# Laying out all 36 tiles of a two-layer transformer in one static plan, and weighing short pieces less

## The chip, the cores and the metric

The kernel runs on one core of one Trainium2 chip. The core has a matrix engine (TensorE, PE in the rows), a vector engine (VectorE, DVE), a scalar engine (ScalarE, ACT), GpSimd (POOL) and a sync engine (SyncE, SP). Each works through its own instructions strictly in the order in which they are written, and they wait for each other through semaphores. The metric is the device time of one execution in microseconds (us); lower is better.

## The reference

Four sequences of 1152 tokens (1024 image patches and 128 text tokens, 64 numbers each) go through two layers:

```python
h = tok(x)                      # 8x8 patches @ W + b + pos_embed
h = concat([h, table[x_txt]])   # 128 rows gathered by id
h = h + attn0(layernorm(h))     # full attention, one head, out / sqrt(64)
h = h + ffn0(layernorm(h))      # product-key memory, below
h = h + attn1(layernorm(h))     # causal attention, one head
h = h + ffn1(layernorm(h))      # 8 experts, top 2 by softmax gate

def ffn0(x):                    # 8 heads
    q = (x @ Wq) / 8
    # two lists of 64 keys per head: top 16 of each, their 256 sums, top 16 of these
    w, ind = product_key_top16(x, Wq_pk, pk_keys)       # softmax weights, row numbers
    k = sum_k(w * keys_table[ind]); v = sum_k(w * values_table[ind])
    return causal_attention(q, k, v) @ Wo               # over the 1152 tokens, per head
```

## The kernel before

A tile is 128 tokens. There are `BATCH` = 4 sequences of `NT` = 9 tiles, 36 tiles in all. Tile `i` of a sequence attends causally to `i + 1` blocks of 128 tokens, so the two causal attentions grow from one block to nine within a sequence and fall back to one at the next.

Each tile passes five chains, written as Python generators whose `yield`s part them into stages; every engine has its own version of each:

- `front`: patches to embedding, layer norm, q, k, v of the first attention.
- `select`: the first attention of the tile (all nine blocks), layer norm, scores against the keys, and on VectorE the two rounds of top 16. It ends with `row_i` (line 1348), the row numbers of the five sparse heads, and with the weights `row_w` (ScalarE line 1010, VectorE lines 1359 to 1361).
- `gather`: GpSimd issues 80 indirect DMAs per tile (line 636) into a ring of three slots; ScalarE weights the rows (line 1027), VectorE adds them up into `kv` (lines 1379, 1380) and frees the slot. `fetch` stands in the planner for GpSimd's part.
- `lookup`: the other three heads read their whole table, streamed by SyncE: 24 rounds of 16 matmuls into `lifted_ps` (lines 797, 799), an exponential on ScalarE (line 1048) and 4 matmuls into `found_ps` (line 774).
- `heads`: the causal attention of the eight memory heads, one head after the other. It begins with `kT` (ScalarE line 1069), takes each head through scores, maximum, exponential, transposes, product and `cx` (line 1427), and ends with the addition to `h` (line 1452).
- `tail`: the second layer of the tile, to the output `outt` (line 1511). `front` tiles of the next sequence and the `tail` of a tile are joined into one chain, `late`.

The chains run as a pipeline. In step `s` stand `select` of tile `s + 3`, `gather` and `lookup` of tile `s + 1`, `heads` of tile `s`, `tail` of tile `s - 1`. The order of the stages on each engine is set before the program is built, by `plan` (line 151): a list scheduler with a cost in us for each stage and engine (`SELECT`, `LOOKUP`, `heads_stages` and so on). It keeps for each stage `rest`, the longest planned path from it to the end of what is planned, and takes of the stages that could start by then the one with the greatest `rest` less `BRIEF` times its own length:

```python
        soon = min(max(t, free[nodes[x][2]]) for x, t in ready.items())
        x = max((x for x, t in ready.items() if max(t, free[nodes[x][2]]) <= soon + SLACK), key=lambda x: rest[x] - BRIEF * nodes[x][3])
```

`BRIEF` is 100, so a piece of 0.7 us stands before one of 4.1 us unless the latter's path is 340 us longer.

`all_steps` (line 223) asks for three plans: the filling (steps -3 to 0: `select` of tiles 0 to 3, `gather` and `lookup` of tiles 0 and 1, `heads` of tile 0), nine steps that are the body of a loop over the sequences and run three times (line 283), and nine steps for the last sequence. A plan knows nothing of the next: each engine writes out one wholly before the other begins. GpSimd and SyncE don't take part: they run in tile order.

## Time and profile before

| | |
|---|---|
| device time, three runs | 5232.42, 5239.86, 5244.81 us; median 5239.86 |
| profiled execution: its own time, its span | 5249.23 us, 5247.2 us |
| busy share PE, DVE, ACT, POOL | 78%, 63%, 46%, 58% |
| mean granted TensorE clock | 0.805 of full |

The span runs from the first to the last instruction. VectorE waits some 0.1 to 0.3 us after most of its instructions for its own semaphore, so its busy share understates how full it is; a wait shown in brackets behind a row is what the engine stood idle before it. In the names tile 1.2 is tile 2 of sequence 1, both counted from 0. The steps of the loop's three passes and of the last plan meet near 1685, 2935 and 4186 us; the filling meets the first pass near 448 us.

### The profile page before, as it was taken

To read this page: it belongs to the slowest core of one execution; us is meant where nothing else is said; L and a number is where in the kernel's file an instruction comes from. 1 tells how busy PE (TensorE), PEld (TensorE's weight loads), DVE (VectorE), ACT (ScalarE), POOL (GpSimd) and SP (SyncE) were. 2 spreads that over 40 slices of the span, in tenths; PEclk is the share of its full clock that TensorE was granted. 3 is DMA by queue.
4 is the path that set the end of the run, shared out by engine and by line. 5 is a ranking of instruction groups with operands and counts; after the bars stand their busy time and mean duration, and the time that the engine had idled before them with its cause. 6 is when DMAs were issued, how large, how long until landed. Compare 5 with 4: busy or idle time off the path is not lost. (4 is left out here: it accounts for less than half of the span.)

```text
span 5247.2 us, 103637 instructions
## 1 busy us (share of the span) xinstructions
PE 4093.3 (78%) x31740; PEld 3461.6 (66%) x31740; DVE 3326.8 (63%) x13439; ACT 2408.0 (46%) x6341; POOL 3046.5 (58%) x2902
## 2 busy tenths in 40 slices
PE   3465888888885888888787688888788678888885
PEld 2464667666774767777676576766677467777764
DVE  3767666666666766666666666766666666767421
ACT  1343545444543545545454345544444355555531
POOL 1675767555556676566554677755555667775600
PEclk9777877888886878888888677788888688888855
DMA  1332333233332333333322233333333233333400
GB/s 25 86 97 70 98 92 94 82 86 77 88 86 56 94 94 95 85 89 87 80 83 76 72 95 92 97 83 88 75 81 88 58 100 101 107 95 93 98 5 1
DMA packets 262032, 426.45 MB, mean 81 GB/s; under 512 B 103904, under 2 KB 104480, under 8 KB 261472
## 3 DMA queue, kind: packets, MB, share of 16 engines
q1 hardware_dynamic: 164000, 229.42, 15.1%
q0 software_dynamic: 92288, 189.06, 15.0%
q8 instruction: 269, 4.41, 0.4%
q14 instruction: 291, 2.38, 0.2%
q10 hardware_dynamic: 5184, 1.18, 0.1%
HBM read 418.23 MB, written 1.18 MB: 80 GB/s over the span
## 5 line engine op out<-in xcount | busy, mean ns | idle before, releaser
L636 POOL DMA_INDIRECT rows<-kv_table,row_i x2880 | 3027.4, 1051 | 1929.0 <-POOLq L634 1066.0
L797 PE MATMUL lifted_ps<-part,spread 128*128 128x128 bf16 x10368 | 1003.0, 238 | 266.3 <-PEq L792 217.1
L774 PE MATMUL found_ps<-table,weight 128*128 128x128 f32 x6912 | 1078.6, 305 | 4.4 <-PEq L769 4.4
L797 PEld LDWEIGHTS lifted_ps<-part,spread 128*128 128x128 bf16 x10368 | 838.9, 109 | 324.4 <-issue 300.4
L1048 ACT ACTIVATE weight<-lifted_ps 128x512 f32<-128x512 f32 x864 | 513.4, 594 | 1111.8 <-ACTq L1047 1107.5
L774 PEld LDWEIGHTS found_ps<-table,weight 128*128 128x128 f32 x6912 | 958.8, 214 | 19.8 <-issue 9.6
L1027 ACT ACTIVATE rows<-rows,row_w 128x128 f32<-128x128 f32 x2880 | 875.0, 392 | 143.5 <-ACTq L1024 142.0
L799 PE MATMUL lifted_ps<-barred,closed 128*128 128x128 bf16 x3456 | 821.2, 238 | 0.0
L664 PE MATMUL heads_ps<-kT,qmT 64*128 64x512 f32 (+3 forms) x960 | 478.3, 613 | 95.0 <-PEq L826 51.0
L1379 DVE TENSOR_TENSOR rows<-rows 128x1024 f32<-128x1024 f32 x540 | 421.2, 780 | 148.5 <-DVEq L1375 94.2
L688 PE MATMUL heads_ps<-vm,heads_probsT 128*128 128x64 f32 x2880 | 442.6, 310 | 44.5 <-PEq L837 42.0
L688 PEld LDWEIGHTS heads_ps<-vm,heads_probsT 128*128 128x128 f32 x2880 | 416.5, 225 | 86.7 <-issue 86.4
L799 PEld LDWEIGHTS lifted_ps<-barred,closed 128*128 128x128 bf16 x3456 | 374.3, 108 | 0.0
L676 PE MATMUL heads_ps<-ident,heads_probs 128*128 128x128 f32 x1440 | 246.5, 310 | 139.4 <-PEq L673 139.1
L664 PEld LDWEIGHTS heads_ps<-kT,qmT 64*128 64x128 f32 x960 | 183.7, 220 | 232.4 <-issue 209.2
L1181 DVE TENSOR_REDUCE heads_nmax<-heads_ps 128x1 f32<-128x256 f32 (+8 forms) x288 | 236.1, 820 | 144.5 <-DVEq L1180 143.1
L1396 DVE TENSOR_TENSOR closed<-rank,reach 128x1024 bf16<-128x1024 uint16 x432 | 296.0, 686 | 48.2 <-DVEq L1394 46.7
L955 ACT ACTIVATE heads_probs<-heads_ps,heads_nmax 128x256 f32<-128x256 f32 (+8 forms) x288 | 226.9, 788 | 210.3 <-ACTq L954 209.3
L676 PEld LDWEIGHTS heads_ps<-ident,heads_probs 128*128 128x128 f32 x1440 | 188.9, 162 | 155.2 <-issue 152.7
L944 ACT ACTIVATE heads_probsT<-heads_ps 128x512 f32<-128x512 f32 (+3 forms) x480 | 215.0, 489 | 140.2 <-ACTq L962 135.5
L650 PE MATMUL select_ps<-ident,xn 128*64 128x128 f32 x144 | 45.6, 317 | 265.4 <-PEq L649 264.9
L1188 DVE RECIPROCAL heads_rinv<-heads_rsum 128x1 f32<-128x1 f32 x288 | 46.7, 162 | 269.6 <-DVEq L1187 269.3
(207 smaller groups left out, 5504.0 us busy)
## 6 DMA issues: line engine op xcount, KB each, us to landing
table<-slots SPq DMA_DIRECT2D x864, 256.0 KB
rows<-kv_table,row_i POOLq DMA_INDIRECT x2880
out<-outt ACTq DMA_DIRECT2D x36, 32.0 KB
patch<-x_in SPq DMA_DIRECT2D x64, 16.0 KB
w_s<-w SPq DMA_DIRECT2D x2, 256.0 KB, 4.3
posb<-pos SPq DMA_DIRECT2D x1, 256.0 KB, 3.0
b_s<-b SPq DMA_DIRECT2D x1, 256.0 KB, 5.0
keys_bd<-keysT SPq DMA_DIRECT2D x16, 8.0 KB, 1.8
```

The lines of the kernel that those rows point to most:

```text
L636: pool.indirect_dma_start(out=rows[:, q % RING, r, :], out_offset=None, in_=kv_table, in_offset=bass.IndirectOffsetOnAxis(ap=row_i[:, i % ...
L664: last = mm(t.ps[:, o + c:o + e], q, k[:, c:e], start=True, stop=not diag)
L676: last = nc.tensor.transpose(t.ps[:, o + j * P:o + (j + 1) * P], t.probs[:, j * P:(j + 1) * P], ident[:])
L688: last = mm(where[:, 0:D], t.probsT[:, j * P:(j + 1) * P], v(j), start=(j == 0), stop=(j == n - 1))
L774: last = mm(found[:, g * P:(g + 1) * P], weight[:, n % 2, m * P:(m + 1) * P], table[:, n % STREAM, m * P:(m + 1) * P], start=(c + m == 0), ...
L797: mm(o, s, part[:, w, g * P:(g + 1) * P], start=(w == 0), stop=False)
L799: last = mm(o, closed[:, half % 2, j:j + 2, :].rearrange("p e s -> p (e s)"), barred[:], start=False, stop=True)
L1027: last = nc.scalar.activation(row, row, ACT.Copy, scale=row_w[:, i % KEPT, g, r:r + 1])
L1048: nc.scalar.activation(weight[:, n % 2, :], lifted[:], ACT.Exp).then_inc(weight_ready, 1)
L1181: V.tensor_reduce(t.nmax[:, g % 2:g % 2 + 1], t.ps[:, o:o + n * P], AX.X, ALU.max, negate=True).then_inc(t.negmax_ready, 1)
L1379: step(V.tensor_tensor(slot[:, 0:n, :], slot[:, 0:n, :], slot[:, n:2 * n, :], ALU.add))
L1396: V.tensor_tensor(closed[:, n % 2, :, :].rearrange("p b (a t) -> p b a t", t=2), rank[:, k, g, half * (KEYS // HALVES):(half + 1) * (KEYS ...
```

## The change

`all_steps` loses the loop. One call of `steps` covers steps -3 to 36, so one plan holds all 36 tiles and every engine's program is written out straight; tile numbers run from 0 to 35 through the four sequences, and waits and addresses that were computed from the loop's register are constants. `BRIEF` goes from 100 to 30: the piece of 0.7 us now yields to one of 4.1 us whose path is 102 us longer. Which stages there are, their costs in the plan, and what waits for what between chains stay as they are, but for the links across the old edges, which are now in the plan. Line numbers after the change are 9 lower from line 287 on.

```diff
-BRIEF = 100
+BRIEF = 30
...
-def all_steps(name, engine, loaded, front, select, gather, lookup, heads, tail):
-    def steps(b, which, last=False):
+def all_steps(name, loaded, front, select, gather, lookup, heads, tail):
+    def steps(which):
...
-        def at(chain, t):
-            return chain(b + 1, t - NT) if t >= NT else chain(b, t)
         for s in which:
             t = s + LEAD
-            if not last or t < NT:
-                add('select', t, at(select, t), select_stages(t % NT), (0, ('select', t - 1), None),
+            if t < BATCH * NT:
+                add('select', t, select(t // NT, t % NT), select_stages(t % NT), (0, ('select', t - 1), None),
                     (0, ('late', s - 1), None), (MARKED, ('gather', t - KEPT), None),
                     (MARKED, ('lookup', t - KEPT), None))
...
             if s > 0:
-                late.append(tail(b, s - 1))
-                times += tail_stages(s)
...
+                b, step = (s - 1) // NT, (s - 1) % NT + 1
+                fronts = FRONT_TILES.get(step, ()) if b + 1 < BATCH else ()
+                late = [front(b + 1, i) for i in fronts] + [tail(b, step - 1)]
...
-    steps(0, range(-LEAD, 1), last=True)
-    with engine.Fori(0, BATCH - 1) as b:
-        steps(b, range(1, NT + 1))
-    steps(BATCH - 1, range(1, NT + 1), last=True)
+    steps(range(-LEAD, BATCH * NT + 1))
```

How instructions moved is seen in three places. The first is TensorE's program at the end of the loop's body, before: `heads_ps` is the memory attention of the pass's last step, `cx` its result, `lifted_ps` the `lookup` of the next pass's second tile.

```order
L664 MATMUL heads_ps<-kT,qmT 128x128
L666 MATMUL heads_ps<-causal,ident_h 128x128
L676 MATMUL heads_ps<-ident,heads_probs 128x128
L688 MATMUL heads_ps<-vm,heads_probsT 128x64
L676 MATMUL heads_ps<-ident,heads_probs 128x128
L688 MATMUL heads_ps<-vm,heads_probsT 128x64
L865 MATMUL heads_ps<-ident,cx 128x128 x4
L871 MATMUL heads_ps<-wo_s,cx 128x64 x4
L283 REGISTER_ALU
L283 COMPARE_AND_BRANCH
L758 MATMUL lifted_ps<-ident,above 128x128 x3
```

After the change, TensorE at the end of the same memory attention (tile 18, the first of the third sequence):

```order
L765 MATMUL found_ps<-table,weight 128x128 x4
L679 MATMUL heads_ps<-vm,heads_probsT 128x64
L749 MATMUL lifted_ps<-ident,above 128x128 x3
L655 MATMUL select_ps<-both_qk0 128x512 x2
L655 MATMUL select_ps<-both_qk0 128x128
L667 MATMUL heads_ps<-ident,heads_probs 128x128
L679 MATMUL heads_ps<-vm,heads_probsT 128x64
L667 MATMUL select_ps<-ident,select_probs 128x128 x9
L856 MATMUL heads_ps<-ident,cx 128x128 x4
L788 MATMUL lifted_ps<-part,spread 128x128 x3
L790 MATMUL lifted_ps<-barred,closed 128x128
```

Before, no matmul of a `lookup` stands among the last heads; the next `lookup` begins behind the branch. After, the `lookup` of tile 19 runs to its end beside these heads and that of tile 20 has begun.

The second place is ScalarE at the end of the filling, before: `sims` and `row_w` belong to `select` of tile 3, `kT` opens `heads` of tile 1.

```order
L944 ACTIVATE xn2T<-select_ps 64x128
L944 ACTIVATE qpkT<-select_ps 128x512
L944 ACTIVATE sims<-select_ps 128x1024
L1010 ACTIVATE row_w<-fin_v 128x128
L283 UNCONDITIONAL_BRANCH
L944 ACTIVATE part<-lifted_ps 128x384
L1069 ACTIVATE kT<-heads_ps 128x4x128
```

And after the change, from the same `qpkT`:

```order
L935 ACTIVATE qpkT<-select_ps 128x512
L1039 ACTIVATE weight<-lifted_ps 128x512
L1060 ACTIVATE kT<-heads_ps 128x4x128
L935 ACTIVATE vm<-kv 128x512
L935 ACTIVATE qmT<-heads_ps 128x512
L935 ACTIVATE sims<-select_ps 128x1024
L946 ACTIVATE heads_probs,heads_rsum<-heads_ps,heads_nmax 128x256
```

`heads` of tile 1 and `lookup` of tile 2 no longer stand behind the last step of `select` of tile 3; `row_w` of tile 3 comes 42 rows after `sims` instead of one.

The third is VectorE where the last tile's rows are chosen (`row_i`), before: `cx` is one head's result of tile 33, `outt` the output of tile 31.

```order
L1427 TENSOR_SCALAR cx<-heads_ps,heads_rinv 128x64
L1396 TENSOR_TENSOR closed<-rank,reach 128x1024
L1343 TENSOR_TENSOR work<-work 128x2000
L1345 TENSOR_TENSOR work<-work 128x960
L1347 TENSOR_REDUCE row_f<-work 128x80
L1348 TENSOR_TENSOR row_i<-row_f,head_off 128x80
L1504 TENSOR_TENSOR select_probs<-select_ps,b2_s 128x512
L1506 TENSOR_TENSOR select_probs<-select_probs,gate 128x512
```

And after the change:

```order
L1370 TENSOR_TENSOR rows<-rows 128x256
L1371 TENSOR_TENSOR kv<-rows 128x2x64
L1334 TENSOR_TENSOR work<-work 128x2000
L1336 TENSOR_TENSOR work<-work 128x960
L1338 TENSOR_REDUCE row_f<-work 128x80
L1339 TENSOR_TENSOR row_i<-row_f,head_off 128x80
L1172 TENSOR_REDUCE heads_nmax<-heads_ps 128x1
L1344 COPY w_sum<-fin_v 128x8
L1345 TENSOR_TENSOR fin_v<-fin_v,w_sum 128x128
```

From `row_i` to the end of tile 33's heads (`h<-heads_ps,h`) stand seven `cx` rows before and two after. So it is through the whole program: of the 18 `row_i` that are written out before, 16 have six to eight `cx` rows left to the next end of heads; of the 36 after, 30 have none to four, four more stand just behind that end, and two come before any heads.

## Rows read from the trace of the kernel before

**Rows 1.** The page's first part: busy us, share of the span, instructions.

```profile
PE 4093.3 (78%) x31740; PEld 3461.6 (66%) x31740; DVE 3326.8 (63%) x13439; ACT 2408.0 (46%) x6341; POOL 3046.5 (58%) x2902
```

**Rows 2.** Stretches: window, us, busy us of each engine (instructions), granted clock, DMA, GB/s.

```profile
370.00:450.00 80.00, 20.71 (x72) 15.05 (x71) 53.08 (x264) 12.57 (x33) 59.86 (x57) 0.55 0.20 53
450.00:1575.00 1125.00, 938.95 (x7582) 800.78 (x7583) 751.73 (x3010) 560.37 (x1462) 668.48 (x640) 0.84 0.34 88
1575.00:1725.00 150.00, 95.94 (x586) 79.19 (x586) 90.05 (x382) 56.75 (x165) 85.13 (x80) 0.64 0.21 57
1725.00:2825.00 1100.00, 918.89 (x7359) 783.23 (x7358) 740.07 (x2977) 544.48 (x1421) 671.29 (x640) 0.84 0.33 89
2825.00:2975.00 150.00, 96.00 (x585) 79.18 (x584) 90.66 (x385) 56.39 (x164) 85.74 (x81) 0.64 0.21 57
2975.00:4075.00 1100.00, 911.02 (x7334) 776.39 (x7334) 738.15 (x2971) 544.16 (x1420) 671.21 (x640) 0.84 0.33 88
4075.00:4225.00 150.00, 97.86 (x667) 80.14 (x665) 95.22 (x411) 58.63 (x168) 90.15 (x86) 0.68 0.23 62
```

**Rows 3.** Timeline of ScalarE at the end of the filling: start, us, what [idle before it].

```profile
395.54 1.02 ACT L944 ACTIVATE sims<-select_ps 128x1024 f32<-128x1024 f32 x1 [3.71 <-ACTq L1003]
447.70 0.31 ACT L1010 ACTIVATE row_w<-fin_v 128x128 f32<-128x128 f32 x1 [51.13 <-ACTq L1009]
...
448.32 0.59 ACT L1069 ACTIVATE kT<-heads_ps 128x512 f32<-128x512 f32 x1
```

**Rows 4.** Timeline of TensorE at the first meeting of two passes.

```profile
1656.80 0.45 PE L676 MATMUL heads_ps<-ident,heads_probs 128*128 128x128 f32 x1 [4.91 <-PEq L673]
...
1672.10 1.94 PE L871 MATMUL heads_ps<-wo_s,cx 128*128 128x64 f32 x8 [0.86 <-PEq L869]
1685.62 0.88 PE L758 MATMUL lifted_ps<-ident,above 128*128 128x128 f32 x3 [11.58 <-PEq L756]
```

**Rows 5.** The loop's own instructions, line 283: count, ns min/median/max, first and last start.

```profile
L283 PEldq COMPARE_BRANCH  x3: 83/3595/3656, 1681.8 to 4182.7; - x3
```

**Rows 6.** Waits of VectorE, `select` and `tail` contexts: us in total, times, longest.

```profile
DVE select_rinv L1188 <- DVEq L1187: 243.7, 62, 10.0
```

**Rows 7.** Timeline, last tile: rows chosen, first gather, `kv` added up, heads 34 end, 35 begin.

```profile
4845.96 0.24 DVE L1348 TENSOR_TENSOR row_i<-row_f,head_off 128x80 uint32<-128x80 f32 x1
...
4867.91 0.94 POOL L636 DMA_INDIRECT rows<-kv_table,row_i  x1 [0.30 <-issue]
...
5004.68 0.29 DVE L1380 TENSOR_TENSOR kv<-rows 128x128 f32<-128x128 f32 x1
...
5048.68 0.22 DVE L1452 TENSOR_TENSOR h<-heads_ps,h 128x64 f32<-128x64 f32 x1 [4.19 <-DVEq L1451]
...
5052.57 0.60 ACT L1069 ACTIVATE kT<-heads_ps 128x512 f32<-128x512 f32 x1 [6.12 <-ACTq L1068]
```

**Rows 8.** Timeline, tile 0: rows chosen, and `kv` added up.

```profile
159.61 0.24 DVE L1348 TENSOR_TENSOR row_i<-row_f,head_off 128x80 uint32<-128x80 f32 x1
...
279.70 0.29 DVE L1380 TENSOR_TENSOR kv<-rows 128x128 f32<-128x128 f32 x1
```

**Rows 9.** Timeline, tiles 1.0 to 1.2 and 1.7: `kT` opens heads, `h` ends them.

```profile
1586.70 0.60 ACT L1069 ACTIVATE kT<-heads_ps 128x512 f32<-128x512 f32 x1 [2.26 <-ACTq L1068]
...
1681.04 0.22 DVE L1452 TENSOR_TENSOR h<-heads_ps,h 128x64 f32 x1 [0.26 <-DVEq L1451]
...
1690.12 0.59 ACT L1069 ACTIVATE kT<-heads_ps 128x512 f32<-128x512 f32 x1
...
1801.73 0.22 DVE L1452 TENSOR_TENSOR h<-heads_ps,h 128x64 f32 x1 [0.62 <-DVEq L1451]
...
1822.46 0.60 ACT L1069 ACTIVATE kT<-heads_ps 128x512 f32<-128x512 f32 x1 [1.83 <-ACTq L1068]
...
1924.76 0.23 DVE L1452 TENSOR_TENSOR h<-heads_ps,h 128x64 f32 x1 [0.36 <-DVEq L1451]
...
2428.27 0.29 DVE L1380 TENSOR_TENSOR kv<-rows 128x128 f32<-128x128 f32 x1
...
2511.24 0.59 ACT L1069 ACTIVATE kT<-heads_ps 128x512 f32<-128x512 f32 x1
```

More of the change, by code:

```diff
@@ L242, in steps @@
             t = s + 1
-            if t >= 0 and (not last or t < NT):
+            if 0 <= t < BATCH * NT:
                 add('fetch', t, iter(FETCH), FETCH, (0, ('fetch', t - 1), None), (0, ('select', t), None),
                     *((g, ('gather', t - (g < RING)), 3 * ((g - RING) % SPARSE) + 2) for g in range(SPARSE)))
-                add('gather', t, at(gather, t), GATHER, (0, ('gather', t - 1), None), (2, ('heads', t - 1), 0),
+                add('gather', t, gather(t // NT, t % NT), GATHER, (0, ('gather', t - 1), None), (2, ('heads', t - 1), 0),
                     *((3 * g, ('fetch', t), g) for g in range(SPARSE)))
-                add('lookup', t, at(lookup, t), LOOKUP, (0, ('lookup', t - 1), None), (0, ('select', t), None),
+                add('lookup', t, lookup(t // NT, t % NT), LOOKUP, (0, ('lookup', t - 1), None), (0, ('select', t), None),
                     (len(LOOKUP) - 1, ('heads', t - 1), 0))
             t = s
-            if t >= 0 and (not last or t < NT):
-                add('heads', t, at(heads, t), heads_stages(t % NT + 1), (0, ('heads', t - 1), None),
+            if 0 <= t < BATCH * NT:
+                add('heads', t, heads(t // NT, t % NT), heads_stages(t % NT + 1), (0, ('heads', t - 1), None),
                     (0, ('gather', t), None), (0, ('lookup', t), None))
-            late, times = [], []
-            if not last and s in FRONT_TILES:
-                late += [front(b + 1, i) for i in FRONT_TILES[s]]
-                times += FRONT * len(late)
             if s > 0:
-                late.append(tail(b, s - 1))
-                times += tail_stages(s)
-            if late:
-                add('late', s, chain_of(*late), times, (0, ('late', s - 1), None), (0, ('select', s + LEAD), SELECT_PSUM),
-                    (len(times) - len(tail_stages(s)), ('heads', s - 1), None))
+                b, step = (s - 1) // NT, (s - 1) % NT + 1
+                fronts = FRONT_TILES.get(step, ()) if b + 1 < BATCH else ()
+                late = [front(b + 1, i) for i in fronts] + [tail(b, step - 1)]
+                add('late', s, chain_of(*late), FRONT * len(fronts) + tail_stages(step), (0, ('late', s - 1), None),
+                    (0, ('select', s + LEAD), SELECT_PSUM),
+                    (len(FRONT) * len(fronts), ('heads', s - 1), None))
         spot = {key: n for n, key in enumerate(made)}
@@ L937, in loaded @@
                 pe.wait_ge(keys_loaded, 16 * 2 * HEADS)
-            all_steps('pe', pe, loaded, front, select, lambda _b, _i: iter(GATHER), lookup, heads, tail)
+            all_steps('pe', loaded, front, select, lambda _b, _i: iter(GATHER), lookup, heads, tail)
         @block.scalar
@@ L1141, in loaded @@
                 act.sem_inc(bq8_ready, -1)
-            all_steps('act', act, loaded, front, select, gather, lookup, heads, tail)
+            all_steps('act', loaded, front, select, gather, lookup, heads, tail)
             act.wait_ge(out_stored, 16)
@@ L1541, in loaded @@
                 dve.sem_inc(w_loaded_dve, -1)
-            all_steps('dve', dve, loaded, front, select, gather, lookup, heads, tail)
+            all_steps('dve', loaded, front, select, gather, lookup, heads, tail)
 def kernel(**inputs):
```

## The prediction, made before the changed kernel had run

> **What bounds the kernel.** I read the busy shares first, then the stretches, then the timelines at the places where one plan ends. No engine is full: TensorE 78%, VectorE 63%, GpSimd 58%, ScalarE 46% [rows 1]. The stretches show how the idle time lies. In three long ones, inside the loop's passes, TensorE is busy 938.95 of 1125, 918.89 of 1100 and 911.02 of 1100 us, or 83% each time, and VectorE 67%; its many small waits for its own semaphore stand beside that, so both are nearly as full as their fixed orders let them be. At the meetings of two plans both fall: TensorE to 95.94, 96.00 and 97.86 of 150 us (64 to 65%), VectorE to 90.05, 90.66 and 95.22 (60 to 63%), and at the end of the filling TensorE to 20.71 of 80 us (26%), while VectorE keeps 53.08 (66%) [rows 2].
>
> The timelines say why. ScalarE copies the scores of tile 3 at 395.54, and its next instruction in order wants the last result of that tile's `select`: it stands idle 51.13 us, and behind it in the order are `kT` and with it all heads of tile 1 [rows 3]. At the first meeting TensorE has only heads of one block left, each 0.45 us behind a wait of 4.91 us, then 11.58 us of nothing before the first matmul of a `lookup` [rows 4]. The order does that: no `lookup` row stands among them, though it could run.
>
> **Part by part, 1: the three meetings.** With one plan the rows of `lookup` stand among the last heads. What that is worth I bound from both sides by making up each engine's busy time at its rate in the long stretches. For TensorE (0.833): 95.94 + 96.00 + 97.86 = 289.8 us is work for 348 us, and 450 were spent: 102 us. For VectorE (0.671): 90.05 + 90.66 + 95.22 = 275.9 is work for 411 us: 39 us. Where VectorE is the engine in need, TensorE's idle time costs nothing, and at the meeting VectorE does a whole `select`. The 39 us are therefore the safer end. But tiles of eight or nine blocks want TensorE and those of one or two want VectorE, and they lie on the two sides of the meeting, so mixing them serves both. I take 60, nearer VectorE's bound; the branch is in these windows (below).
>
> **2: the filling.** By TensorE, 20.71 us of busy time is worth 25 us, so 55 of 80 are lost; by VectorE 53.08 is worth 79, so 1 is lost [rows 2]. Heads 1 and `lookup` 2 can start up to 51 us earlier [rows 3], but VectorE must still do `select` 3 and then 4. I take 20.
>
> **3: the end.** The last tile's rows are chosen at 4845.96; its gathers begin only at 4867.91, 22 us late, because GpSimd is still at the tile before. `kv` is added up at 5004.97, and heads 35 begin at 5052.57, 48 us later, because heads 34 end at 5048.68 [rows 7]. The new order has two `cx` rows left of tile 33 at `row_i` instead of seven, so heads 34 should end before the gathers do. Bounds: 0 (the heads that went ahead only made `select` later) and 70. I take 25.
>
> **4: the loop itself.** The branch on TensorE took 3.595 and 3.656 us when taken and 0.083 when not [rows 5]; 7 us in all, inside the windows of part 1. The register operations for `h` and for the waits on gathered rows I cost at 1 us: they are few and stand beside waits. The Trainium skill ("Runtime: NRT & Kernel Launch", section Instruction fetch mechanics) says that straight code is streamed in blocks and that a taken branch out of the fetched window stalls; the trace agrees, 3.6 against 0.083 us. By that rule alone the change would give 7 us, no more.
>
> **5: the order inside the passes**, with `BRIEF` at 30 and the whole future in `rest`. All instructions are the same, so only waits can change. The trace of before doesn't show the new order. VectorE waited 62 times, 243.7 us in all, for the context of `select` or `tail` [rows 6], 6.8 us per tile; a third of that better or worse is 80 us over 36 tiles, and I keep 80 on both sides and take 0. Moved against each other are above all `select` and `heads`: after the change a tile's rows are chosen when none to four heads of two tiles earlier are left, before with six to eight. `select` runs half a tile less ahead. What has to fit into the rest is the gather. On a free machine it takes 279.99 - 159.61 = 120 us from chosen rows to `kv` [rows 8]; in tile 1.7 before, `kv` was ready at 2428.56 and heads began at 2511.24, 83 us of slack [rows 9]. That slack shrinks by four to five heads, of 12 to 14 us each in the short tiles (94 and 112 us for eight, rows 9) and more in the long ones, to a third or less. I cost the shorter lead at nothing where the heads of a tile last more than 120 us; where they don't, it is the slower rival below.
>
> **Sum.** 60 + 20 + 25 + 1 = 106 us. The profiled execution took 5249.23 us, so it becomes 5143; the median of the runs, 5239.86, is 0.9982 of it, which gives 5134. The bounds of parts 1 to 4 are 41 and 228 us: 5199 and 5012.
>
> **Rivals.**
> *VectorE alone decides.* Then only its idle time at the meetings comes back, 39 + 1 + 1 = 41 us: 5199. For it: ScalarE and TensorE both wait for VectorE's `select` there [rows 3]. Against it: TensorE is busy 83% in between, and with waits for handovers hardly has room.
>
> *TensorE alone decides.* Then all its lost time comes back: 102 + 55 + 25 = 182 us, 5058. For it: TensorE has the highest share of all engines in the long stretches. A part of it has a mechanism of its own, the clock. At the meetings the granted clock is 0.64, 0.64 and 0.68 against 0.84, and 0.55 in the filling [rows 2]: TensorE waits for short pieces and falls to the lower of its levels, 1.2 GHz. At 0.84 the 289.8 us would be some 225 and the 20.71 us 14, so up to 72 us more of TensorE's time are at stake beside its idle time, which would make 4986, the far edge of this case. The Trainium skill ("TensorE: Matmul & The Clock Gate", section Why this matters for your kernels) says that idle gaps between bursts take the clock down; by that rule the trace agrees. Against it: this helps only where TensorE is the one that is waited for.
>
> *The spent lead (slower).* Heads of tile t wait for its rows, since these are chosen only as heads t-1 begin. Heads of one and two blocks lasted 94 us (1586.70 to 1681.04) and 112 (1690.12 to 1801.73), those of three blocks 102 (1822.46 to 1924.76) [rows 9]; against 120 us for the gather that is up to 26 + 8 + 18 = 52 us for a sequence, 208 for four, if no lead is left, and the heads still to go give back some 12 us each. It decides against the change once it eats the 106 us, half of the full price, or 2.9 us in each of 36 tiles. At three quarters of its price, 156 us, the time is 5290. For it: tile 1.2's heads already began late, at 1822.46, 21 us after those of 1.1 ended [rows 9]. Against it: the plan counts gathers at 100 us a tile and most heads rows last longer.
>
> *Nothing.* The new order loses inside the passes (part 5) what the meetings give: 5240.
>
> **Chances.** A time within 0.2% (10 us) of before counts as the same, which is about what can be told. The forecast, 5095 to 5190: 0.48. VectorE alone, 5190 to 5225: 0.17. TensorE alone and the clock, 4986 to 5095: 0.16. Nothing: 0.05. The spent lead: 0.14. So faster 0.81, same 0.05, slower 0.14. The range for 8 in 10 goes from 5040, which leaves out the outermost of TensorE's case, to 5280, which takes in most of the slower one; by itself the forecast's range is 5095 to 5190.
>
> **What would show it.** Right: no stretch of 150 us anywhere between 450 and 4800 us in which TensorE is under 75% busy or its clock under 0.7; ScalarE's wait of 51 us for `row_w` gone and `kT` of tile 1 near 400 us; the branch rows gone; `kT` of the last tile within 10 us of its last `kv`; counts of all instructions but the loop's unchanged, VectorE's busy time within 1%. Wrong: long stretches with VectorE under 65% busy, and `kT` coming more than 5 us behind the end of the heads before it in many tiles, with the last `kv` or the last `found_ps` just ahead of it: then the lead was too short. A total over 5230 with full meetings means that part 5 was worth less than nothing.

## The result, and the profile after

The kernel after takes 5197.49 us (median of 6 runs, 5183.19 to 5207.96) against 5235.35 us for the kernel before in the same runs: a ratio of 0.9924, 95% interval 0.9903 to 0.9945. It is faster by 38 us. The forecast was 5134, a gain of 106; the time lies outside the forecast's own range (5095 to 5190), inside its range for 8 in 10, and at that of the rival "VectorE alone decides" (5199). The profiled execution took 5193.17 us, 56 less than the one before. The two profiles differ by more than the medians do, so terms read from the two profiles have to add up to 56 us and not to 38.

The page's first part, engine by engine as in [rows 1], and then the same stretches as in [rows 2], with the same columns:

```profile
PE 4147.1 (80%) x31740; PEld 3497.5 (67%) x31740; DVE 3324.5 (64%) x13439; ACT 2414.7 (47%) x6341; POOL 2905.1 (56%) x2902
```

```profile
370.00:450.00 80.00, 66.69 (x552) 57.14 (x550) 49.94 (x278) 36.36 (x96) 60.79 (x64) 0.82 0.37 103
450.00:1575.00 1125.00, 924.28 (x7229) 781.52 (x7228) 757.62 (x3017) 558.01 (x1469) 666.73 (x666) 0.83 0.33 86
1575.00:1725.00 150.00, 118.65 (x899) 102.78 (x900) 100.89 (x387) 66.60 (x185) 86.00 (x86) 0.80 0.32 88
1725.00:2825.00 1100.00, 906.87 (x7130) 766.06 (x7129) 745.80 (x3002) 543.52 (x1420) 641.71 (x646) 0.83 0.32 86
2825.00:2975.00 150.00, 124.92 (x901) 106.44 (x899) 91.97 (x382) 66.27 (x180) 90.41 (x93) 0.75 0.30 83
2975.00:4075.00 1100.00, 907.29 (x7112) 767.34 (x7112) 742.34 (x2994) 539.80 (x1412) 633.39 (x639) 0.83 0.32 85
4075.00:4225.00 150.00, 128.61 (x927) 109.68 (x927) 92.39 (x395) 72.08 (x197) 93.27 (x94) 0.75 0.32 88
```

The change did to TensorE what was said. At the three meetings it is busy 118.65, 124.92 and 128.61 us of 150, 82 us more in all than in [rows 2]; at the filling's end 66.69 of 80 instead of 20.71. VectorE gained next to nothing there: 100.89, 91.97 and 92.39 against 90.05, 90.66 and 95.22, 9.3 us in all, and 3.1 less at the filling's end. Even these 9.3 us are less than such windows can tell, since they are fixed in time and the work in them is not: the kernel below that has VectorE's order of before, without the loop, already shows 290.9 us there, 15.0 more. In the long stretches it is the other way: TensorE does less in each than before (30 us less over the three), VectorE 16 us more. TensorE's work has been spread out, and the pace is nearly as it was: what the meetings gained on TensorE the stretches beside them lost in part.

The stretches between are better followed by milestones. In us: the end of `heads` (last `h`), and the choice of the rows (`row_i`), of the named tiles.

| | heads 0.3 | heads 0.8 | heads 1.8 | heads 2.8 | heads 3.8 | rows 1.0 | rows 2.0 | rows 3.0 | rows 3.8 |
|---|---|---|---|---|---|---|---|---|---|
| before | 819 | 1583 | 2832 | 4084 | 5199 | 1301 | 2549 | 3798 | 4846 |
| after | 753 | 1510 | 2739 | 3976 | 5143 | 1309 | 2542 | 3774 | 4820 |

The heads ran 66 us ahead from the filling on and 108 ahead at the third meeting. `select` was 8 us behind, then 7, 24 and 26 ahead. The heads are work that was pulled forward; `select` is what the end waits for. In the last sequence the heads gave 52 of their 108 us back.

ScalarE at the end of the filling, after (timeline; it answers to [rows 3]). The 51 us wait is gone, and `kT` of tile 1 comes 50 us earlier:

```profile
395.72 0.60 ACT L1039 ACTIVATE weight<-lifted_ps 128x512 f32<-128x512 f32 x1 [1.22 <-ACTq L1038]
398.58 0.60 ACT L1060 ACTIVATE kT<-heads_ps 128x512 f32<-128x512 f32 x1 [2.26 <-ACTq L1059]
```

The last tile, after (timelines of VectorE, GpSimd and ScalarE; they answer to [rows 7]). The rows are chosen 26 us earlier, and the first gather follows in 1 us instead of 22:

```profile
4819.65 0.24 DVE L1339 TENSOR_TENSOR row_i<-row_f,head_off 128x80 uint32<-128x80 f32 x1
...
4820.80 0.95 POOL L627 DMA_INDIRECT rows<-kv_table,row_i  x1 [12.33 <-POOLq L625]
...
4956.27 0.29 DVE L1371 TENSOR_TENSOR kv<-rows 128x128 f32<-128x128 f32 x1
...
4981.09 0.23 DVE L1443 TENSOR_TENSOR h<-heads_ps,h 128x64 f32<-128x64 f32 x1 [4.84 <-DVEq L1442]
...
4986.90 0.60 ACT L1060 ACTIVATE kT<-heads_ps 128x512 f32<-128x512 f32 x1 [6.95 <-ACTq L1059]
```

From chosen rows to `kT` it is 167 us instead of 207, but `kT` comes 30 us behind the last `kv`: heads 34 end at 4981.

Where VectorE waits (groups of waits: us in total, times, longest), the kernel before and then the one after; `select_rinv` of before is [rows 6]:

```profile
DVE heads_rinv L1188 <- DVEq L1187: 269.3, 166, 13.8
...
DVE heads_nmax L1181 <- DVEq L1180: 143.1, 123, 9.2
```

```profile
DVE heads_nmax L1172 <- DVEq L1171: 269.5, 161, 10.2
DVE heads_rinv L1179 <- DVEq L1178: 200.6, 151, 14.1
DVE select_rinv L1179 <- DVEq L1178: 162.4, 64, 8.8
DVE select_nmax L1172 <- DVEq L1171: 98.7, 51, 11.4
DVE rows L1370 <- DVEq L1366: 75.1, 54, 6.9
```

Two kinds of wait fell, by 81 us (`select_rinv`) and 69 (`heads_rinv`), and one rose by 126: the maximum of a head's scores. Nearly all of the rise is at the first head of a tile: over the 36 tiles VectorE waits there 157 us, before 21 (each a sum of the idle time in front of the first `heads_nmax` of a tile, where it is over 0.5 us). One of them, in VectorE's timeline after:

```profile
4577.83 0.29 DVE L1371 TENSOR_TENSOR kv<-rows 128x128 f32<-128x128 f32 x1
...
4582.39 0.68 DVE L1387 TENSOR_TENSOR closed<-rank,reach 128x1024 bf16<-128x1024 uint16 x1
4589.01 0.96 DVE L1172 TENSOR_REDUCE heads_nmax<-heads_ps 128x1 f32<-128x768 f32 x1 [5.94 <-DVEq L1171]
```

The last `kv` of the tile is added at 4577.83, and 11 us later in the order stands the maximum of scores that must first be made from it. VectorE idles 5.94 us. Before, half of the tiles had 60 us or more between the two; after, half have under 21.

**An account of VectorE.** From the first `row_i` to the last (36 tiles), all its instructions in the trace add up to a busy time, small gaps of up to 0.5 us (its own handovers) and waits over 0.5 us. Behind the last `row_i` comes the drain. In us:

| kernel | busy | small gaps | waits | drain | end | end less waits and drain |
|---|---|---|---|---|---|---|
| before | 3140 | 795 | 752 | 399 | 5245 | 4094 |
| after | 3142 | 796 | 722 | 370 | 5189 | 4097 |
| five plans, `BRIEF` 30 | 3143 | 794 | 657 | 359 | 5113 | 4097 |
| one plan, `BRIEF` 100 | 3158 | 802 | 805 | 329 | 5253 | 4119 |
| five plans, `BRIEF` 10 | 3145 | 787 | 806 | 374 | 5273 | 4093 |

The last column stays within 26 us here, and within 41 with the kept lead below (4078). That is no more than book-keeping, since every order has the same instructions: it says where on VectorE the difference between two orders lies, in the waits and the drain, and not that VectorE sets the pace. This change took 30 us from the waits and 29 from the drain.

### The profile page after: what moved, and what is told of

Same layout as the page of the kernel before. It is cut to its first block and busy times, and to the rows that moved or that the text cites. A ratio compares the mean times of both kernels' runs of the same rounds, so it can differ in the third digit from the quotient of the medians.

```text
span 5191.2 us, 103449 instructions
## 1 busy us (share of the span) xinstructions
PE 4147.1 (80%) x31740; PEld 3497.5 (67%) x31740; DVE 3324.5 (64%) x13439; ACT 2414.7 (47%) x6341; POOL 2905.1 (56%) x2902
## 5 line engine op out<-in xcount | busy, mean ns | idle before, releaser
L627 POOL DMA_INDIRECT rows<-kv_table,row_i x2880 | 2886.0, 1002 | 2014.5 <-POOLq L625 1168.4
L788 PE MATMUL lifted_ps<-part,spread 128*128 128x128 bf16 x10368 | 978.3, 234 | 128.9 <-PEq L783 107.8
L765 PE MATMUL found_ps<-table,weight 128*128 128x128 f32 x6912 | 1064.8, 303 | 11.5 <-PEq L760 11.0
L765 PEld LDWEIGHTS found_ps<-table,weight 128*128 128x128 f32 x6912 | 944.4, 212 | 29.3 <-issue 20.8
L788 PEld LDWEIGHTS lifted_ps<-part,spread 128*128 128x128 bf16 x10368 | 817.8, 107 | 186.6 <-issue 162.8
L790 PE MATMUL lifted_ps<-barred,closed 128*128 128x128 bf16 x3456 | 808.8, 234 | 0.0
L655 PE MATMUL heads_ps<-kT,qmT 64*128 64x512 f32 (+3 forms) x960 | 463.1, 596 | 33.5 <-PEq L674 17.8
L679 PE MATMUL heads_ps<-vm,heads_probsT 128*128 128x64 f32 x2880 | 431.9, 305 | 34.4 <-PEq L828 32.6
L667 PE MATMUL heads_ps<-ident,heads_probs 128*128 128x128 f32 x1440 | 257.7, 320 | 173.2 <-PEq L664 172.9
L641 PEld LDWEIGHTS select_ps<-ident,xn 128*64 128x64 f32 x144 | 17.6, 122 | 285.3 <-issue 285.2
```

The costliest lines, as they stand in the source:

```text
L627: pool.indirect_dma_start(out=rows[:, q % RING, r, :], out_offset=None, in_=kv_table, in_offset=bass.IndirectOffsetOnAxis(ap=row_i[:, i % ...
L655: last = mm(t.ps[:, o + c:o + e], q, k[:, c:e], start=True, stop=not diag)
L667: last = nc.tensor.transpose(t.ps[:, o + j * P:o + (j + 1) * P], t.probs[:, j * P:(j + 1) * P], ident[:])
L679: last = mm(where[:, 0:D], t.probsT[:, j * P:(j + 1) * P], v(j), start=(j == 0), stop=(j == n - 1))
L765: last = mm(found[:, g * P:(g + 1) * P], weight[:, n % 2, m * P:(m + 1) * P], table[:, n % STREAM, m * P:(m + 1) * P], start=(c + m == 0), ...
L788: mm(o, s, part[:, w, g * P:(g + 1) * P], start=(w == 0), stop=False)
```

## The experiments

All but two of the kernels do the same work, most of them in another order; the two repeat one piece of work. Ratios are to the kernel before, timed beside each on the same chip (its medians 5222 to 5237 us). These medians differ by up to 15 us, and so may those of two kernels that were not timed side by side.

### The parts of the change, one at a time

One plan with the old weight, in the kernel after:

```diff
-BRIEF = 30
+BRIEF = 100
```

> The change's one plan, but BRIEF left at 100 (one part of the change alone). Theory A, the plan's edges were worth what TensorE lost there (about 106 us) and BRIEF at 30 ate half of it: about 5135 us, faster than the change's 5197. Theory B, VectorE sets the pace and the order inside the passes matters little: within 15 us of 5197. Theory C, most of the gain is BRIEF's: 5220 to 5240.

5252.64 us, ratio 1.0031 (1.0014 to 1.0047): slower than before. Its stretches, with the columns of [rows 2]:

```profile
450.00:1575.00 1125.00, 913.99 (x7037) 762.06 (x7038) 735.15 (x2933) 536.00 (x1408) 652.30 (x653) 0.81 0.31 84
1575.00:1725.00 150.00, 117.97 (x983) 101.33 (x982) 101.76 (x442) 72.71 (x203) 92.13 (x92) 0.84 0.33 92
1725.00:2825.00 1100.00, 890.26 (x6931) 743.25 (x6929) 726.70 (x2903) 528.23 (x1381) 621.22 (x625) 0.82 0.31 83
2825.00:2975.00 150.00, 121.32 (x956) 103.62 (x955) 98.62 (x434) 67.28 (x189) 94.67 (x95) 0.80 0.33 92
2975.00:4075.00 1100.00, 892.42 (x7033) 747.56 (x7030) 737.16 (x2963) 536.72 (x1405) 632.00 (x632) 0.82 0.31 84
4075.00:4225.00 150.00, 120.96 (x972) 104.66 (x973) 99.83 (x419) 73.55 (x203) 91.79 (x93) 0.81 0.33 92
```

The meetings are full and the granted clock there is 0.80 to 0.84, yet nothing is gained. Against before, TensorE does 70 us more work at the three meetings and 72 less in the three long stretches, and VectorE 24 more (15 of which the kernel without a loop has too, with the plans not joined) and 31 less. The work that fills the meetings was taken from the stretches beside them.

The new weight alone, in the kernel before, loop and all:

```diff
-BRIEF = 100
+BRIEF = 30
```

> The kernel before with its loop and its three plans, and BRIEF at 30 (the other part alone). Theory A: BRIEF costs some 50 us, 5285. Theory B: within 15 us of 5235. Theory C: 5195 to 5210, as fast as the whole change.

5125.22 us, ratio 0.9794 (0.9769 to 0.9820).

The straight program alone: the kernel after with `BRIEF` 100 and the plans cut where they were. VectorE's and ScalarE's instructions come in the same order as before, one by one.

```diff
-    steps(range(-LEAD, BATCH * NT + 1))
+    for first, end in ((-LEAD, 1), (1, 10), (10, 19), (19, 28), (28, 37)):
+        steps(range(first, end))
```

> No loop, but the plans as before (filling, then four of nine steps), BRIEF at 100: the same order of instructions as before, without branch and registers. All theories: the branch's 7 us and no more, 5228; if straight code or constant addresses are worth more by themselves, 5200 to 5220.

5219.45 us, ratio 0.9963 (0.9941 to 0.9986). TensorE's timeline at the first meeting and, last, at the third:

```profile
1679.04 1.94 PE L863 MATMUL heads_ps<-wo_s,cx 128*128 128x64 f32 x8 [0.86 <-PEq L861]
1688.25 0.87 PE L750 MATMUL lifted_ps<-ident,above 128*128 128x128 f32 x3 [7.27 <-PEq L748]
...
4165.44 0.87 PE L750 MATMUL lifted_ps<-ident,above 128*128 128x128 f32 x3 [7.38 <-PEq L748]
```

And the kernel before at the third meeting:

```profile
4182.97 0.87 PE L758 MATMUL lifted_ps<-ident,above 128*128 128x128 f32 x3 [7.92 <-PEq L756]
```

The idle time at the first meeting is 7.27 us where it was 11.58 [rows 4], 4.3 us less, and the second has the same two values within 0.05. At the third, where the branch of before is not taken, it is 7.38 and was 7.92. So a taken branch cost some 4 us of TensorE's time here, 9 in all, which is inside the interval of the gain (7 to 31 us). ScalarE's wait of 51 us is still in this kernel's trace (51.09).

The filling and the first pass in one plan, the later edges kept, `BRIEF` 100:

```diff
-    steps(range(-LEAD, BATCH * NT + 1))
+    for first, end in ((-LEAD, 10), (10, 19), (19, 28), (28, 37)):
+        steps(range(first, end))
```

> As the one with five plans and no loop, but the filling and the first nine steps are one plan; the three later meetings stay, BRIEF at 100. In the change the heads of tile 0.3 ended 66 us earlier than before. Theory A: the filling's 20 us of the forecast, 5210. Theory B: VectorE's time comes back only where it lay idle, 1 to 10 us here, 5220. Theory D, the filling is where the whole gain came from: 5170 to 5200.

5235.39 us, ratio 1.0004 (0.9982 to 1.0027). The end of the filling and the first meeting in this kernel:

```profile
370.00:450.00 80.00, 59.77 (x541) 53.64 (x542) 46.22 (x253) 36.79 (x100) 60.82 (x63) 0.81 0.37 106
1575.00:1725.00 150.00, 82.00 (x429) 65.61 (x429) 96.10 (x385) 35.47 (x91) 54.61 (x55) 0.58 0.14 39
```

TensorE does 39 us more at the filling's end than before, and 14 us less at the next meeting (82.00 after 95.94): idle time that is filled in one place comes back in part in another.

The four together turn the explanation over. The gain came with the weight: 2.1% alone. Joining plans brought nothing: from five plans (5219) the joined filling leads up to 5235, and joining all to 5253.

### The best of both, the last edge, and the lead

The three edits, each in the kernel after with its `BRIEF` of 30, are: the five plans of above; one edge put back ahead of the last sequence; and a link by which the plan places the thirteenth stage of heads t (number 12, counted from 0) behind the whole `select` of tile t + 2.

> The five plans as before written out without a loop, and BRIEF 30: the order of the loop with BRIEF 30 (5125 us), without branches and registers. At BRIEF 100 that took 5219 against 5237 with the loop. All theories: 5105 to 5120; under 5100 if straight code is worth more than the branches.

5122.07 us, ratio 0.9797 (0.9773 to 0.9821): faster than both kernels, and the same as the loop with 30 (5125.22), which has the same order on VectorE and ScalarE, so that the straight program gave nothing that can be told here.

```diff
-    steps(range(-LEAD, BATCH * NT + 1))
+    for first, end in ((-LEAD, 28), (28, 37)):
+        steps(range(first, end))
```

> The change, but the last nine steps are a plan of their own, BRIEF 30. The traces have tiles 0.0 to 2.8 equally far in the change and in the loop with BRIEF 30 (heads of 2.8 end at 3976 and 3974 us), and the last sequence 1167 against 1112 us. Theory L: the edge makes select catch up just before the last sequence, where VectorE has no front tiles to do: 5130 to 5165. Rival E: one edge resets the drift once of three times: 5175 to 5190.

5166.14 us, ratio 0.9883 (0.9854 to 0.9912): one edge returns 31 of the 75 us that lie between 5197 and 5122. Whether that is the edge or only another order is not shown, since the weight's neighbours below differ by as much.

```diff
-                    (0, ('gather', t), None), (0, ('lookup', t), None))
+                    (0, ('gather', t), None), (0, ('lookup', t), None), (12, ('select', t + 2), None))
```

> The change (one plan, BRIEF 30) with one more link in the plan: the thirteenth stage of a tile's heads comes after the whole select of the tile two further on. Counted in the written order, rows are then chosen 1.76 to 2.2 tiles ahead of the heads, where the change has 1.03 to 1.54, the kernel before 1.76 to 2.3 and the loop with BRIEF 30 1.3 to 2.0. No wait is added on the chip, only the order differs. Theory L, one plan costs time because it leaves select no lead: 5100 to 5150, at least the 5125 of the loop with BRIEF 30 give or take 25. Rival E, it isn't the lead but the length of the plan (its order drifts from real durations): 5180 to 5210, as the change.

5287.86 us, ratio 1.0104 (1.0076 to 1.0132). The link was there to keep `select` as far ahead of the heads as it was before, and the kernel became slower than before.

Where the 5122 come from, in the stretches of the five-plan kernel with 30 (columns as in [rows 2]):

```profile
450.00:1575.00 1125.00, 951.97 (x7665) 812.30 (x7665) 761.27 (x3047) 573.48 (x1513) 675.71 (x662) 0.85 0.33 89
1575.00:1725.00 150.00, 103.14 (x744) 86.69 (x743) 98.53 (x470) 54.45 (x150) 81.60 (x84) 0.70 0.26 74
1725.00:2825.00 1100.00, 911.77 (x7352) 776.50 (x7351) 750.78 (x3004) 561.96 (x1479) 676.30 (x659) 0.86 0.32 89
2825.00:2975.00 150.00, 102.11 (x813) 87.70 (x813) 104.07 (x512) 56.54 (x158) 81.50 (x84) 0.74 0.27 76
2975.00:4075.00 1100.00, 915.61 (x7203) 780.90 (x7202) 752.93 (x3013) 551.60 (x1447) 682.63 (x670) 0.84 0.31 88
4075.00:4225.00 150.00, 111.73 (x905) 96.03 (x906) 103.58 (x382) 65.13 (x178) 81.13 (x76) 0.76 0.28 82
```

TensorE is 68 to 74% busy at the meetings, less than in the two one-plan kernels above, and the kernel is 2% faster. VectorE does 306.2 us of work there. The one plan with 100 has nearly as much, 300.2, and takes 5253 us, so VectorE's work at the meetings doesn't tell the two apart. The long stretches do: VectorE does 2265 us in the three of them here, 2230 before, 2199 in the one plan with 100. VectorE's waits in the same kernel, and then in the one with the kept lead:

```profile
DVE heads_rinv L1180 <- DVEq L1179: 224.0, 148, 13.8
DVE select_rinv L1180 <- DVEq L1179: 146.7, 64, 8.8
DVE heads_nmax L1173 <- DVEq L1172: 145.5, 138, 11.8
```

```profile
DVE heads_rinv L1179 <- DVEq L1178: 277.5, 195, 13.8
DVE heads_nmax L1172 <- DVEq L1171: 190.0, 152, 9.3
DVE select_rinv L1179 <- DVEq L1178: 158.5, 55, 9.2
...
DVE rows L1370 <- DVEq L1366: 125.3, 61, 7.9
```

With 30 in five plans `select_rinv` is as low as after (146.7) and `heads_nmax` as low as before (145.5). With the kept lead the first maxima of the tiles cost 21 us instead of 157, but `heads_rinv` is 77 us longer than after, `rows` 50, and the drain is 434 us instead of 370. The wait was removed and came back elsewhere.

### What VectorE's and TensorE's time is worth

In the kernel after, an operation that compares 128x4000 numbers in the row search is done twice per tile:

```diff
                 step(V.tensor_tensor(hot4, fin_t[:].unsqueeze(1).broadcast_to([P, CAND, TOPK, SPARSE]),
                                      places[:].unsqueeze(2).broadcast_to([P, CAND, TOPK, SPARSE]), ALU.is_equal))
+                step(V.tensor_tensor(hot4, fin_t[:].unsqueeze(1).broadcast_to([P, CAND, TOPK, SPARSE]),
+                                     places[:].unsqueeze(2).broadcast_to([P, CAND, TOPK, SPARSE]), ALU.is_equal))
```

> The change, with one VectorE instruction of select (the comparison of line 1326, 2.66 us and 0.15 us for its own semaphore) done twice in each tile: 101 us more of VectorE's time, nothing else; the plan isn't told. Theory B, VectorE sets the pace: 80 to 101 us more than 5197, about 5290. Rival, TensorE does: under 35 us more, 5200 to 5230.

The group of the added operation on its line:

```profile
L1326 DVE TENSOR_TENSOR work<-fin_t,places x36: 2657/2658/2660, 149.7 to 4890.5; 128x4000 uint16<-128x4000 uint16 x36
```

36 times 2.658 us and a small gap of 0.15 each: 101 us. The time is 5282.26 us, ratio 1.0097 (1.0062 to 1.0132), 85 us above the kernel after, or 84% of what was added. With the two intervals this difference is good to some 20 us either way. VectorE's waits hardly covered any of it: they are 714 us, after 722.

The four matmuls of the tile against the keys, done twice in the kernel after:

```diff
+                for c in range(4):
+                    last = mm(y.ps[:, c * 256:(c + 1) * 256], qpkT[:, c * P:(c + 1) * P], keys_bd[:, c, :],
+                              start=True, stop=True)
```

> The change, with the four TensorE matmuls of select against the keys (line 734) done twice in each tile: 1.8 to 3.4 us more of TensorE's time per tile, 65 to 120 us in all, in a place where VectorE waits for it. The same on VectorE cost 85 us for 101 added. Theory B, VectorE sets the pace: under half of what is added, 10 to 50 us, 5205 to 5245. Rival, TensorE sets it too: 60 to 110 us more, 5260 to 5305.

The two groups of costly lines in that kernel:

```profile
L734 PE MATMUL select_ps<-keys_bd,qpkT 128*128 128x256 f32 x288 | 85.3, 448 | 3.9 <-PEq L732 3.9
...
L737 PE MATMUL select_ps<-keys_bd,qpkT 128*128 128x256 f32 x288 | 70.1, 387 | 0.0
```

Together 155.4 us, where the one line of the kernel after has 88.0 (its row of the same view):

```profile
L734 PE MATMUL select_ps<-keys_bd,qpkT 128*128 128x256 f32 x288 | 88.0, 459 | 4.5 <-PEq L732 4.5
```

The time is 5258.99 us, ratio 1.0050 (1.0032 to 1.0068), 62 us above the kernel after for 67 us of matmuls. That is more than the 10 to 50 expected if VectorE sets the pace, and at the lower end of the 60 to 110 of the rival that TensorE sets it too; the two intervals make it good to some 15 us either way. It need not be TensorE's throughput: these matmuls stand in the chain of `select`, and VectorE's waits grew from 722 to 757 us in the profiled execution, which at 5231.53 us was the fastest of the kernel's runs. I take from it that time in the chain of `select` is paid nearly in full on either engine. For the same reason the doubled comparison, which is in that chain too, doesn't part VectorE's throughput from the chain's length; the unchanged waits alone don't do it either. TensorE's time elsewhere, in `lookup` say, was not measured by itself, so that which engine sets the pace outside this chain is not shown.

### A dearer start of heads

The first stage of `heads` gets a higher cost in the plan, so that its chain is begun earlier: in the kernel after, and then also in five plans with 30.

```diff
-    return [ops(pe=1.5, act=1.9), ops(pe=0.23 * n * depth(n), dve=biggest), ops(act=exp)] + HEADS * head \
+    return [ops(pe=3, act=3.5), ops(pe=0.23 * n * depth(n), dve=biggest), ops(act=exp)] + HEADS * head \
```

> The change, with one entry of the plan's costs raised: the first stage of heads counts 3 us on TensorE and 3.5 on ScalarE instead of 1.5 and 1.9. On the chip nothing but the order differs. In the change's trace VectorE waits 157 us in total for the first maximum of a tile's heads (24 of 36 times over 2 us), before 21 us, in the loop with BRIEF 30 44 us. Theory P, one plan lets heads, lookup and select of neighbouring tiles begin together, and the plan counts the way to the first maximum (some 8 us on the chip) too short: that wait falls under 80 us and the time to 5110 to 5150. Rival, there is nothing left to put in between, or the wait only moves: 5180 to 5205.

> The same raised entry in the five plans without a loop, BRIEF 30 (5122 us). There the first maximum costs VectorE 42 us. Theory P: at most 20 us less, 5100 to 5120. Rival: no difference, 5115 to 5130.

One plan: 5183.26 us, ratio 0.9898 (0.9874 to 0.9922). Five plans: 5191.85, ratio 0.9918 (0.9894 to 0.9942). The first maxima fell from 157 to 54 us, and of the 103 us only 14 reached the time of the one plan (two medians that were not timed side by side). The five plans became 70 us slower by the same edit.

### How smooth is the weight?

The weight at 10, 25, 40 and 60, the last three in both forms:

> The five plans without a loop, BRIEF 10 instead of 30 or 100. At 100 the time was 5219, at 30 5122, and VectorE's waits for the contexts of select and tail 214 and 116 us. If what helps is that long pieces of select aren't put off, 10 does as well or a little better, 5100 to 5130. If 30 is a balance and heads suffer at 10: 5140 to 5200.

> One plan, BRIEF 25 instead of 30. Theory S (each written order is nearly a draw: small changes of what the plan is told move the time by one per cent and more): anywhere in 5130 to 5290, more than 20 us from the 5197 of 30. Theory R (the time follows BRIEF and the number of plans in a regular way): 5185 to 5215.

> Five plans, BRIEF 25. 30 gave 5122, 10 gave 5282. Theory S: more than 20 us from 5122 either way, most likely slower, since 5122 is the lowest of all so far. Theory R: 5115 to 5160, and below one plan with the same BRIEF by 30 to 75 us.

> One plan, BRIEF 40. Between 30 (5197) and 100 (5253). Theory R: 5195 to 5225. Theory S: outside of that.

> Five plans, BRIEF 40. Between 30 (5122) and 100 (5219). Theory R: 5120 to 5160, and 30 us or more below one plan with BRIEF 40. Theory S: 5160 to 5230, and five plans may well be the slower.

> One plan over all steps, BRIEF 60. If the gain of 30 over 100 came by a smooth effect of how readily short pieces are taken, 60 lies between 5197 (30) and 5253 (100), and above its five-plan twin by 30 to 75 us. If each written order is a draw with a spread of about 1%, it can lie anywhere from 5150 to 5290 and the twin can be slower.

> Five plans without a loop, BRIEF 60. Smooth effect: between 5122 (30) and 5219 (100), near 5215 as at 40. A draw: anywhere from 5120 to 5280, with VectorE's waits between first and last row choice 650 to 800 us and the time following them.

All written orders of the two forms, median us (ratio to before, 95% interval):

| `BRIEF` | five plans, no loop | one plan | one less five |
|---|---|---|---|
| 10 | 5283 (1.0086; 1.0064 to 1.0107) | | |
| 25 | 5202 (0.9938; 0.9917 to 0.9959) | 5227 (0.9990; 0.9967 to 1.0014) | 25 |
| 30 | 5122 (0.9797; 0.9773 to 0.9821) | 5197 (0.9924; 0.9903 to 0.9945) | 75 |
| 40 | 5212 (0.9962; 0.9942 to 0.9981) | 5230 (1.0004; 0.9983 to 1.0024) | 18 |
| 60 | 5244 (1.0029; 0.9996 to 1.0062) | 5220 (1.0002; 0.9985 to 1.0018) | -25 |
| 100 | 5219 (0.9963; 0.9941 to 0.9986) | 5253 (1.0031; 1.0014 to 1.0047) | 33 |
| 30, dearer start | 5192 (0.9918; 0.9894 to 0.9942) | 5183 (0.9898; 0.9874 to 0.9922) | -9 |

Three things follow. The setting 30 is not the bottom of a smooth valley: 25 costs 80 us more in five plans and 40 costs 90, and there 60 is worse than 100. In one plan, 30 stands alone as well: at 25, 40 and 60 the ratio is 0.9990 to 1.0004, no gain, so the 38 us of the kernel after belong to the one order that 30 and one plan make, and not to a lower weight as such. And joining the plans costs 20 us in the mean of six pairs, with a standard error of 14 (the differences scatter by 35): it cannot be told from nothing. A gain of the forecast's size is excluded, since the best pair has 25 us.

## Why the prediction was wrong, step by step

**Parts 1 and 2, the meetings and the filling: 80 us forecast. These are the steps that failed.** The windows did nearly what was said: the emptiest 150 us between 450 and 4800 start at 470 us and are 74% busy, where 75% was the mark; no stretch of that length is at a granted clock under 0.7; the wait of 51 us is gone and `kT` of tile 1 comes at 399. The time did not follow. At equal weight joining moved the time by -25 to +75 us (the table), not by -80; at the weight of before it cost 33 (5219 to 5253). The step that failed is the conversion of busy time at the meetings into time by the rate of the long stretches (0.833 for TensorE, 0.671 for VectorE), as if those stretches would keep their rate. They did not: with one plan and the old weight they fell to 0.811 and 0.661, 72 and 31 us of work, which is all that TensorE had gained at the meetings (70) and more than VectorE had (24). A full window was work moved, and not time won. In the kernel after, by the same windows, TensorE's rate fell to 0.824 and VectorE's rose to 0.675, while VectorE's work at the meetings rose by 9.3 us, or 14 at its rate, where the lower end of the forecast was 39. Nor was the low share of VectorE a sign of two plans meeting: after the change it is still 61 to 62% at two of the three places, and before there are stretches of 150 us at 62% inside a pass too (from 3675 and from 3950 us). What holds it down there is not shown. In the filling the heads came 66 us earlier and `select` 8 later. The filling's own gain was forecast at 20 us; the joined filling with all else kept was 16 us slower than the five plans.

The sentence in the prediction that decided it was "I take 60, nearer VectorE's bound", argued from mixing long tiles and short ones. The mixing is real on TensorE (82 us more work at the meetings); it does not reach the time. That the tiles of one or two blocks want VectorE isn't seen in the trace either: VectorE is 70% busy over the heads of a sequence's first tile before, 62 to 65% over those of the second and 67% over those of the last.

**Part 3, the end: 25 us forecast, 29 in the profile**, from 399 to 370 us of drain. Right in size and half right in reason: the gather's late start went as forecast (22 to 1 us), but the heads of tile 34 did not end before the gathers. They ended 25 us behind the last `kv`, so the mark "within 10 us" failed. One plan isn't needed for it: in five plans with 30 the drain is 359 us.

**Part 4, the straight program: 8 us forecast, 7 of them inside part 1.** Measured alone, 5219.45 against 5237.09 before, 0.37% (0.14 to 0.59%), some 18 us; with 30, 5122.07 against 5125.22, nothing to be told. Neither speaks against 8. The trace gives 3.6 us per taken branch on TensorE [rows 5], and without it the idle time fell by 4.3 us at each of the two meetings where it was taken and by 0.5 at the third. The Trainium skill ("Runtime: NRT & Kernel Launch", section Instruction fetch mechanics) has the stall of a taken branch in words without a time, and the trace agrees with it.

**Part 5, the order inside the passes: 0 ± 80 forecast. This term was mis-sized.** The weight alone brought 110 us with the loop and 97 in five plans (5219 to 5122), 55 in one plan (5253 to 5197). The row chosen for it, `select_rinv` [rows 6], was the right one: 243.7 us went to 162.4 after and 146.7 in five plans. Taking a third of that wait as the whole band left out `heads_rinv` and `heads_nmax`, which moved by up to 69 and 126 us. The spread of the written orders is some 160 us over seven settings in five plans (5122 to 5283) and 70 over six in one plan, 105 with the kept lead. What the prediction said of the gather's slack was right: at tile 1.7, 18 us lie between the last `kv` and `kT`, where 83 did before. An honest term would have been 0 ± 80 for either order, the one before included, and wide beside every other term of the sum.

**The sum.** By the forecast's own parts: 80 us from meetings and filling, 25 from the end, 1 net of the loop. What the runs show on the way from before to after, one edit behind the other: -16 us for the straight program (5235 to 5219), +33 for the joined plans at 100, -55 for the weight in one plan, together the 38. The largest of these is the weight, and it was costed at nothing; by the table it is a draw, since with one plan neither 25 nor 40 nor 60 brings it.

**The rivals.** "VectorE alone decides" had the right time, and VectorE's time in the chain of `select` is indeed paid at 84%; but TensorE's time in that chain is paid as well. Its mechanism, 39 us back at the meetings, did not happen, so the agreement of 5199 with 5197 is luck. "TensorE alone and the clock" is out: TensorE's idle time and its granted clock at the meetings were regained (0.64 to 0.68 before, 0.75 to 0.80 after, 0.80 to 0.84 in the one plan with 100) and the time was not. "The spent lead" pointed at the right wait. It held heads back on the gather in few places: in the sequences after the first, `kT` comes 3 to 7 us behind the end of the heads before it in 21 of 27 tiles; in the other six, the fourth and fifth tile of each sequence, 12 to 13 us, with the last `kv` 4 to 5 us ahead. In the first sequence it is 21 and 20 us at tiles 0.1 and 0.2. Before had such places too (21 us at tile 1.2, [rows 9]). What it did was to hold VectorE at the first maximum of the tiles, for 136 us more than before. But two cures of it (the kept lead, the dearer start) took 136 and 103 us of that wait away and made the kernel 90 us slower and 14 us faster: the lead is one place in which an order shows its slack, and not a cause that can be priced by itself. The mark "total over 5230 with full meetings" named the outcome of the one plan with 100: full meetings, 5253.

**What stays open.** Which feature of a written order makes it good. The account places the difference in VectorE's waits and the drain without saying which engine causes it, and no single wait in the list follows the time over all kernels. Whether 30 in five plans is more than a lucky order was not settled: its neighbours at 25 and 40 say that it is mostly one.

## What to carry to other kernels

Where engines run a long, fixed, interleaved order, don't count an engine's idle windows as gains before it is known that this engine's time is paid. Adding work tells which chain is paid: here 84% of 101 us on VectorE and 62 of 67 us on TensorE, both in the chain of `select`, so the test named the chain and not the engine; add work outside the chain too. When a window has been filled, look at the stretches beside it: here they lost what it gained. Take every new order as a draw, here 5122 to 5283 us from one constant: try several settings of it with and without the change, and keep the best order measured.

## What was not expected of the hardware

- A taken branch cost TensorE 3.6 us [rows 5] and the other engines little, as ScalarE's and VectorE's rows at the same line show in the trace of before. Group of the loop's instructions by engine (ns, minimum, median, maximum):

```profile
L283 ACTq COMPARE_BRANCH  x3: 40/45/55, 1686.9 to 4187.9; - x3
L283 DVEq COMPARE_BRANCH  x3: 55/63/63, 1688.1 to 4189.1; - x3
```

- A straight program of all 36 tiles fetched no more instructions than a loop over three passes: the instruction queues moved 6.65 MB after and 6.79 before. Part 3 of the page of the kernel after has for them (packets, MB, share of the DMA engines' span):

```profile
q8 instruction: 266, 4.36, 0.3%
q14 instruction: 280, 2.29, 0.1%
```

- With the same matmuls, TensorE's busy time differs by 138 us between orders, 4052.5 us (five plans, 30) to 4190.3 (kept lead), at mean granted clocks of 0.828 and 0.812 of its full 2.4 GHz. Its busy share is 79% in both, 179 us apart in their spans (5114.9 and 5293.4), so that the share by itself said nothing of the time.
